# A wait for the next chunk's pair copies in front of the gathers of a chunk, in a three-layer cross-interaction kernel

## The diff under test

In each chunk that has gathers, GpSimd waits, behind layer 1's low part and ahead of the first gather, until the three pair copies of the next chunk have landed. (`x0_pairs_in` has one semaphore per buffer; a copy adds 16 to it.) It then adds 1 to `waits_held`, on which nothing waits.

```diff
                     done = lows_of(1, chunk, 0, split, pos)
                     if c == 2 and len(fields_at[c]):
                         start_group(bt + 2, False)
+                    if len(fields_at[c]):
+                        ahead = (c + 1) // 2 if c < CHUNKS - 1 else CHUNKS // 2
+                        pool.wait_ge(x0_pairs_in[(c + 1) % 2],
+                                     16 * X0_PAIRS_DMAS * (bt * (CHUNKS // 2) + ahead + 1))
+                        pool.sem_inc(waits_held, 1)
                     gather(fields_at[c])
                     split, pos = split + len(SPLITS[1]), pos + SLX
```

## What the kernel has to compute

```python
x0 = xk = e
for idx, (W, b) in enumerate(params):          # W: 39 x fields of xk x 128
    z = relu(einsum('bhd,bkd,hks->bsd', x0, xk, W) + b[None, :, None])
    if idx != 2:
        xk = z[:, :64, :]; direct.append(z[:, 64:, :])
    else:
        direct.append(z)
logit = sum(concatenate(direct, axis=1), axis=-1)   # then two relu layers and a dot
```

## Where the time went without the edit

| | |
|---|---|
| time, median of 3 runs | 2497.6 us (2495.29 to 2497.61) |
| profiled execution: its own time | 2499.63 us |
| its span in the profile | 2497.9 us |
| mean granted TensorE clock | 0.997 of full speed |
| TensorE (PE) busy | 2389.9 us (96%) |
| VectorE (DVE) busy | 2228.9 us (89%) |
| GpSimd (POOL) busy | 1692.3 us (68%) |
| ScalarE (ACT) busy | 1508.6 us (60%) |
| DMA, mean over the span | 193 GB/s |
| GpSimd low parts of 128x1024 | 384, mean 2389 ns |
| GpSimd gathers | 624, mean 1097 ns |
| chain of waits that ended last | PE 64%, issue 11%, POOL 11%, DMA 6%, DVE 4%, ACT 3% |

### Profiler output for the unedited kernel

One profiled execution on the slowest core, in us unless ns is written; L12 is line 12 of the kernel. 1 busy time (PEld: TensorE's weight loads), 2 busy tenths in 40 slices (PEclk: granted clock), 3 DMA queues, 4 the chain that ended last, 5 costly groups with the idle time before them and its releaser, 6 DMA issues.

```text
span 2497.9 us, 27181 instructions
## 1 busy us (share of the span) xinstructions
PE 2389.9 (96%) x7840; PEld 1466.8 (59%) x7840; DVE 2228.9 (89%) x1358; ACT 1508.6 (60%) x1798; POOL 1692.3 (68%) x1093
## 2 busy tenths in 40 slices
PE   0599999999999999999999999999999999999999
PEld 0266666666666666666666666666666666666653
DVE  0599999999999999999999999999999999999960
ACT  0366666666566666656666666666666666666652
POOL 6467777776877777686777767677776777753340
PEclk9899999999999999999999999999999999999999
DMA  2877877787778778777877887788777778877620
GB/s 69 239 206 190 222 209 194 195 213 209 187 215 210 206 186 215 208 193 204 215 212 182 211 211 195 198 217 213 184 208 213 198 191 214 222 183 204 199 62 0
DMA packets 267897, 481.11 MB, mean 193 GB/s; under 512 B 20075, under 2 KB 42715, under 8 KB 267797
## 3 DMA queue, kind: packets, MB, share of 16 engines
q1 hardware_dynamic: 146950, 275.14, 42.6%
q10 hardware_dynamic: 100480, 200.29, 29.7%
q0 software_dynamic: 20448, 5.45, 1.7%
HBM read 470.96 MB, written 9.84 MB: 192 GB/s over the span
## 4 chain that ended last, share of the span: by engine, by line
PE 64%; issue 11%; POOL 11%; DMA 6%; DVE 4%; ACT 3%; POOLq 0%; SPq 0%; DVEq 0%; ACTq 0%
PE z L796 31%; PE z L775 31%; POOL emb L409 7%; DMA idx<-in_ids 4%; DVE prod L479 4%; POOL lo_parts L251 3%; PE z L897 1%; DMA x_pairs<-x_transposed 1%; PE xk L897 1%; ACT xk L631 1%; ACT hi_parts L610 1%; ACT stage L593 1%; PE direct L897 1%; DMA x_diag<-x_transposed 0%; ACT xk L630 0%
## 5 line engine op out<-in xcount | busy, mean ns | idle before, releaser
L479 DVE TENSOR_TENSOR prod<-x_pairs,xk 128x2048 f32<-128x2048 f32 x640 | 1435.3, 2280 | 119.7 <-PE z L796 63.6
L775 PE MATMUL z<-prod,w_plain 128*128 128x512 f32 (+2 forms) x2688 | 1264.1, 594 | 40.0 <-DVE prod L479 40.0
L251 POOL TENSOR_TENSOR lo_parts<-prod,hi_parts 128x1024 fp32r<-128x1024 f32 x384 | 917.2, 2389 | 476.5 <-ACT hi_parts L610 453.4
L610 ACT CAST hi_parts<-prod 128x1024 fp32r<-128x1024 f32 x766 | 796.9, 1048 | 707.5 <-DVE prod L479 498.1
L796 PE MATMUL z<-hi_parts,w_lo 128*128 128x512 f32 (+1 forms) x1536 | 850.4, 554 | 7.1 <-POOL lo_parts L251 6.1
L409 POOL DMA_INDIRECT emb<-in_tbl,idx x624 | 684.8, 1097 | 245.3 <-issue 173.1
L775 PEld LDWEIGHTS z<-prod,w_plain 128*128 128x128 f32 (+2 forms) x2688 | 510.5, 190 | 439.9 <-issue 366.1
L796 PE MATMUL z<-hi_parts,w_hi 128*128 128x512 f32 (+1 forms) x1536 | 611.1, 398 | 0.0
L796 PE MATMUL z<-lo_parts,w_hi 128*128 128x512 f32 (+1 forms) x1536 | 606.8, 395 | 0.0
L796 PEld LDWEIGHTS z<-hi_parts,w_lo 128*128 128x128 f32 (+1 forms) x1536 | 289.8, 189 | 221.6 <-issue 137.6
L796 PEld LDWEIGHTS z<-lo_parts,w_hi 128*128 128x128 f32 (+1 forms) x1536 | 292.2, 190 | 181.8 <-issue 141.6
(11 more groups left out here) (69 smaller groups left out, 651.4 us busy)
## 6 DMA issues: line engine op xcount, KB each, us to landing
x_pairs<-x_transposed SPq DMA_DIRECT2D x64, 2432.0 KB
x_pairs<-x_transposed ACTq DMA_DIRECT2D x64, 2432.0 KB
x_diag<-x_transposed SPq DMA_DIRECT2D x128, 546.0 KB
x_diag<-x_transposed ACTq DMA_DIRECT2D x64, 546.0 KB
x_pairs<-x_transposed SPq DMA_DIRECT2D x64, 256.0 KB
emb<-in_tbl,idx POOLq DMA_INDIRECT x624
x_diag<-x_transposed SPq DMA_DIRECT2D x128, 78.0 KB
x_transposed<-stage SPq DMA_DIRECT2D x32, 156.0 KB
```

Source lines behind the costliest of these rows:

```text
L251: engine.tensor_tensor(lo_parts[0:rows, place:place + m, :], held[0:rows, at:at + m, :], hi, ALU.subtract).then_inc(done, 1)
L479: nc.vector.tensor_tensor(prod[0:rows, pos % RING, 0:n, :], a, xk.unsqueeze(1).broadcast_to([rows, n, N]), ALU.mult).then_inc(prod_ready, 1)
L610: nc.scalar.copy(hi_parts[0:rows, place:place + m, :], held[:, at:at + m, :]).then_inc(hi_ready, 1)
L775: return nc.tensor.matmul(z[n][:], w, held[0:rows, i, :], start=first, stop=last)
```

## Timing with the edit

Slower: a run takes 18.4% more time than it did.

| | before | after |
|---|---|---|
| time, median of 8 runs | 2497.60 us (2495.29 to 2499.39) | 2958.25 us (2950.59 to 2962.86) |
| ratio | | 1.1842, 95% interval 1.1828 to 1.1855: slower |
| profiled execution: its own time | 2499.63 us | 2948.51 us |
| span in its profile | 2497.9 us | 2946.8 us |
| mean granted TensorE clock | 0.997 | 0.932 |

The chunks with gathers are 58, so 460.7 us is 7.9 us a chunk. On the page, three groups show where it went: the gathers wait for the copies, TensorE for GpSimd's low parts, VectorE for product slots that TensorE holds. The columns are busy us, mean ns | idle us before the group, releaser.

What follows compares the result with a forecast made beforehand. The prediction took TensorE to bound the kernel, with little room on GpSimd. Low parts 6.6 to 8.3 us late, less 0.8 us slack, add about 6.8 us to 58 chunks: 2497.6 + 394 = 2892, predicted as 2890 us, range 2810 to 2960.

Steps and rivals of the forecast that it cites:

- TensorE bounds the chunk, and there are only 0.8 us of slack behind the first low part: Layer 2's first low part: ready at about 1253.0, taken by TensorE at 1253.77; TensorE hardly idles, 36.9 us a chunk.
- The copies land 20.5 to 21 us after their issue: Next chunk's pair copies: issued at 1224.03, DMA traffic falls to nothing at about 1245, so landing takes 20.5 to 21 us.
- The gathers take 12.5 to 14.2 us behind the copies: GpSimd's gathers, 14.2 us before: away from the copies' traffic the 2.93 us one may shorten, leaving 12.5 to 14.2 us.
- the forecast 6.6 to 8.3: Layer 2's first low part starts 33 to 35 us after the copies' issue, not 26.5: 6.6 to 8.3 us late.
- The delay is not made up, since late low parts hold slots and these hold the next copies: Loop across chunks: late low parts hold product slots, delaying the next layer-1 product, its pair copies and again the gathers.
- 58 chunks grow by 6.8 us each, 394 us: Chunks with gathers: lateness less slack is 6 to 7.5 us, about 6.8 us for each of 58, 394 us in all.
- a lower clock of a pausing TensorE: TensorE's pauses: a lower clock there, like late transposes, pushes the time above the sum; no size given.
- On the other side the idle time and the slack would take up the delay: GpSimd's 4.45 us idle and 0.8 us slack absorb the delay: 2495 us; chance of no change 0.02, of faster 0.01.

## Looking back

### Why the prediction was right in its mechanism and short in its sum

The main cause: with the wait, GpSimd's nine or ten gathers of a chunk start only when the next chunk's pair copies have landed: in the chunk read, 21.6 us after the copies' issue instead of 7.9. The six low parts of layer 2, queued behind the gathers, start at 33.8 us instead of 26.5, and TensorE, which was busy 96% of the time before, waits for them. TensorE's clock halves in that wait, and the slow matmuls behind it are 106 of the 460.7 us. The kernel went from 2497.6 to 2958.25 us, ratio 1.1842 (1.1828 to 1.1855). With the same wait put behind the gathers it took 2498.64 us, so the wait by itself costs nothing where the copies land before it is reached.

The forecast was 2890 us, in a range of 2810 to 2960. The measured time lies 68 us over it and inside the range by 2 us; two of the eight runs, at 2961.6 and 2962.9 us, lie above the range. That it fell inside is in part luck: no term of the sum gave the clock a price. Point by point:

- **TensorE bounds the chunk, and there are only 0.8 us of slack behind the first low part.** Held. TensorE waited 269 us for GpSimd's low parts after the change, 6.1 us before it. In the chunk read the low part came 7.3 us late and TensorE paused 6.47 us; the difference is the 0.8 us.
- **The copies land 20.5 to 21 us after their issue.** Held: the profile has the last copy landed 19.9 us after its own issue, at 1250.24, which is 20.8 us after the first copy's. But the first gather starts 0.8 us behind the landing, at 21.6 us; the sum had nothing for that.
- **The gathers take 12.5 to 14.2 us behind the copies.** 12.2 us, a little under. The tenth gather, of 2.93 us before, took 0.94 us, and the mean fell from 1097 to 977 ns. The later start and the shorter gathers cancel: the low parts came 7.3 us late, within the forecast 6.6 to 8.3.
- **The delay is not made up, since late low parts hold slots and these hold the next copies.** Held. VectorE's idle time ahead of its pair products went from 119.7 to 564.4 us, 515.0 of it ended by TensorE. Behind the first group, all chunks with gathers took 34.1 to 38.4 us before and 42.5 to 45.5 us with the change.
- **58 chunks grow by 6.8 us each, 394 us.** This is the term that was mis-sized, in two ways that go against each other.
  - The growth from late low parts alone is 354 us, 6.1 us a chunk. That is measured with the clock's fall taken away: with matmuls of zero weights added in TensorE's pause (six in most chunks, 5.3 us), which change no result, the changed kernel took 2851.8 us at a granted clock of 0.996. The loop gives every chunk nearly one length, not the old one plus 6.8: 36.86, 35.80, 38.41 and 34.07 us became 42.4, 42.4, 41.5 and 42.4. The 42.4 are 33.5 us from the copies' issue to the first low part, 4.9 for two low parts, 1.7 for the six matmuls that free the next product's slot, and 2.3 for that product. The third of these, with TensorE's transposes, the longest before, grew by only 3.1 us; it has nine gathers where the others have ten, which is 1.25 us less ahead of the low parts.
  - The half clock adds the other 106 us, 1.8 us a chunk. The forecast named "a lower clock of a pausing TensorE" as a thing that pushes the number up, and gave it no price. In the chunk read TensorE paused 6.47 us for the first low part; the granted clock fell to 0.5, the 1.2 GHz level, and the matmuls of 512 columns right behind the pause started 0.43 us apart instead of 0.23. They stand ahead of the six matmuls that free the slot which the next chunk's first product needs, so their slowness lies on the loop. With and without the added matmuls the first low part starts 33.3 us after the copies' issue, on average; from there to the next issue it is 9.0 us with them and 10.7 without. 354 and 106 make the 460 measured.
- **On the other side the idle time and the slack would take up the delay.** They took up a part of it only: the gathers start 13.7 us later, 4.45 us of GpSimd's idle time and 2.0 us of shorter gathers come off, and the low parts were still 7.3 us late.

On the clock, the Trainium skill, page "TensorE: Matmul & The Clock Gate", Part 1, says that the engine's default is the half rate, and that activity releases it; an idle engine falls back to 1.2 GHz. This case's trace agrees: the granted clock of 1.00 fell over a pause of 6.47 us, to 0.52 in the stretch behind it, and was 1.00 again in the next one, with TensorE at work. The same part of the Trainium skill gives 426.7 ns from start to start for 512 columns at the low level, which is the 0.43 us of the trace, and 215.7 ns at the high level, where the trace has 0.23 us; the measurement decides for this kernel.

What the runs leave open: the 106 us are what the added matmuls won back. These are 5.3 us of work in most pauses. TensorE still waits for the low part behind them, 1.74 and 0.29 us in the two chunks read; whether they hold anything up elsewhere wasn't tried, so the clock's own price could be a little more. What the late transposes cost after the change was not isolated either. Their waits are 68 us in 15 groups (121.7 less the 53.6 at the start), in the chunk that with the added matmuls is shorter than its neighbours, 41.5 against 42.4 us. Not shown either is why the first gather starts 0.8 us behind the landing.

### What to carry to other kernels

On an engine that works in order, the price of a wait is what stands behind it in the queue: here six low parts that a TensorE busy 96% of the time needed, while most of the gathers themselves had time; the same wait behind the gathers was free. Only the last gather of a group was needed soon, by the transposes. Work out the new loop from event to event (issue, landing, gathers, two low parts, the slot's matmuls, the next product) and compare its length with each chunk's, not with the mean. When the bounding engine starts to pause, price its clock too: take the matmuls right behind the pause at nearly twice their length (here 0.43 us instead of 0.23) and ask whether they lie on the loop.

### What the runs showed of the hardware

- A pause of 4.22 us in TensorE's work, too, had the granted clock at half behind it: 0.50 from 1315 to 1317 us in the kernel with two gathers ahead of the wait, which took 2837.8 us, and matmuls 0.43 us apart. Behind pauses of 1.74 us (zero-weight matmuls added) and 2.84 us (wait ahead of the last five gathers) the clock was 1.00 and the matmuls started 0.23 us apart.
- With matmuls of a zero weight tile in the pauses, the mean granted clock was 0.996.
- How long a gather held GpSimd differed with its place in the chunk and did not follow the copies' traffic. In the chunk read before the change, nine of ten took 0.94 to 0.96 us while the copies moved up to 395 GB/s, and the tenth 2.93 us as that traffic ended. Over the chunks with gathers after the first, only the sixth and the tenth gather ever took over 1.1 us before (up to 3.7), and only the first with the change (up to 2.4). The cause is open.
- A float32 matmul of 512 columns stands in the trace as two records and took 0.87 us (10.46 us for twelve); the float32r matmuls of the split parts took 0.23 us each at the full clock.
